# Sigmoid folded into the WKV denominator, R projection moved up, joint root of both norms, 13 routing stages instead of 14

## The edit

The R projection of the next chunk is issued right behind its V projection, no longer behind the output product. ScalarE makes relu(r + 33) early in a chunk and exp(33 - that) from it; VectorE multiplies the denominator by 1 plus this, and the factor is exp(-ln(den e^-14) - 14), with no VectorE pass between logarithm and exponential. The denominator's sum is made ahead of the V product, the numerator's sum behind the denominator. One logarithm and one exponential serve both norms' inverse deviations. Routing subtracts the maximum first and tests the difference, and takes the magnitude in fewer passes.

```diff
+RFLOOR = 33.0
+LOGSHIFT = 14.0
...
             def proj_r(c, buf, first=False):
                 if not first:
-                    pe.wait_ge(S("garg_ready"), c)
+                    pe.wait_ge(S("rtop_ready"), c)
                 project(2, buf, pR, "r_ready")
...
                     ranks(r)
                 if has1:
                     proj_v(c + 1, nxt)
+                    proj_r(c + 1, nxt)
                 if not is0:
                     pe.wait_ge(S("h2T_ready"), c)
                     if planned:
...
                                   start=False, stop=k == TILES - 1)
                 m.then_inc(S("attn_ready"), 1)
-                if has1:
-                    proj_r(c + 1, nxt)
...
-            def inv_std(c, mv, lnv, rstd, moments, logged, ready):
-                act.wait_ge(S(moments), c + 1)
-                act.activation(lnv[:], mv[:, :, 1], ACT.Ln, bias=eps[:, 0:1]).then_inc(S(logged), 1)
-                act.wait_ge(S(logged), c + 1)
-                act.activation(rstd[:], lnv[:], ACT.Exp, scale=-0.5).then_inc(S(ready), 1)
-
-            def std1(c):
-                inv_std(c, mv1, lnv1, rstd1, "moments1_ready", "lnv1_ready", "rstd1_ready")
-
-            def std2(c):
-                inv_std(c, mv2, lnv2, rstd2, "moments2_ready", "lnv2_ready", "rstd2_ready")
-
-            def norm(c, dst, rstd, shift, ready):
-                for k in range(TILES):
-                    m = act.activation(dst[:, k, :], xs[:, bass.ds(c * TILES + k, 1), :], ACT.Identity,
-                                       scale=rstd[:, k:k + 1], bias=shift[:, k:k + 1])
-                m.then_inc(S(ready), 1)
+            def inv_std(done, c1, c2):
+
+                which = slice(0 if c1 is not None else 1, 2 if c2 is not None else 1)
+                if c1 is not None:
+                    act.wait_ge(S("moments1_ready"), c1 + 1)
+                if c2 is not None:
+                    act.wait_ge(S("moments2_ready"), c2 + 1)
+                act.activation(lnv[:, which, :], mv[:, which, :, 1], ACT.Ln, bias=eps[:, 0:1]).then_inc(S("lnv_ready"), 1)
+                act.wait_ge(S("lnv_ready"), done)
+                act.activation(rstd[:, which, :], lnv[:, which, :], ACT.Exp, scale=-0.5).then_inc(S("rstd_ready"), 1)
+
+            def take_x1(c):
+                act.activation(xs[:, bass.ds(c * TILES, TILES), :], til(pAttn[:]), ACT.Copy).then_inc(S("x1_ready"), 1)
 
...
             def step(c, odd=False):
                 is0, has1, has2, has = step_kind(c)
                 buf = par_of(c, odd)
-                if has2:
-                    std1(c + 2)
-                if not is0:
-                    act.wait_ge(S("moments2_ready"), c)
-                    act.activation(xs[:, bass.ds((c - 1) * TILES, TILES), :], til(pAttn[:]), ACT.Copy)\
-                        .then_inc(S("x1_ready"), 1)
-                    std2(c - 1)
                 if has:
                     factors(c, buf, 1)
+                    act.wait_ge(S("r_ready"), c + 1)
+                    act.activation(rtop[:], pR[:], ACT.Relu, bias=rfloor[:, 0:1]).then_inc(S("rtop_ready"), 1)
+                if has2 or not is0:
+                    inv_std(c + 3, c + 2 if has2 else None, None if is0 else c - 1)
+                if not is0:
+                    take_x1(c - 1)
+                if has:
+                    act.wait_ge(S("rtop_ready"), c + 1)
+                    act.activation(rexp[:], rtop[:], ACT.Exp, scale=-1.0, bias=rfloor[:, 0:1]).then_inc(S("rexp_ready"), 1)
                 if has2:
                     norm1(c + 2)
-                if has:
-                    act.wait_ge(S("r_ready"), c + 1)
-                    act.activation(rabs[:], pR[:], ACT.Abs).then_inc(S("rabs_ready"), 1)
-                    act.wait_ge(S("rabs_ready"), c + 1)
-                    act.activation(rexp[:], rabs[:], ACT.Exp, scale=-1.0).then_inc(S("rexp_ready"), 1)
...
                     act.wait_ge(S("den_ready"), c + 1)
-                    act.activation(lden[:], mean[:, 0, :], ACT.Ln).then_inc(S("lden_ready"), 1)
-                    act.wait_ge(S("garg_ready"), c + 1)
-                    act.activation(gfac[:], garg[:], ACT.Exp).then_inc(S("gfac_ready"), 1)
+                    act.activation(lden[:], mean[:, 0, :], ACT.Ln, scale=math.exp(-LOGSHIFT)).then_inc(S("lden_ready"), 1)
+                    act.wait_ge(S("lden_ready"), c + 1)
+                    act.activation(gfac[:], lden[:], ACT.Exp, scale=-1.0, bias=logshift[:, 0:1]).then_inc(S("gfac_ready"), 1)
                 if has1:
...
             def norm2(c, go):
 
-                dve.wait_ge(S("rstd2_ready"), c + 1)
+                dve.wait_ge(S("rstd_ready"), c + 4)
+                dve.wait_ge(S("x1_ready"), c + 1)
                 for t in range(TILES):
-                    m = dve.tensor_scalar(xn2[:, t, :], xs[:, bass.ds(c * TILES + t, 1), :], mv2[:, t, 0:1],
-                                          rstd2[:, t:t + 1], ALU.subtract, ALU.mult)
+                    m = dve.tensor_scalar(xn2[:, t, :], xs[:, bass.ds(c * TILES + t, 1), :], mv[:, 1, t, 0:1],
+                                          rstd[:, 1, t:t + 1], ALU.subtract, ALU.mult)
                     if t == TILES // 2:
                         go()
                 m.then_inc(S("xn2_ready"), 1)
...
             def means(c, buf, go):
                 odds, ov = fac[:, buf, 2, :], fac[:, buf, 3, :]
                 dve.wait_ge(S("facs_ready"), c * 2 + 2)
+                dve.wait_ge(S("states_ready"), c + 1)
+                dve.tensor_tensor(mean[:, 0, :], odds, state[:, 0, 0:CHUNK], ALU.add)\
+                    .then_inc(S("mean_ready"), 1)
+                go()
                 dve.tensor_tensor(ov, odds, pV[:], ALU.mult).then_inc(S("vprods_ready"), 1)
-                go(2)
-                dve.wait_ge(S("vprods_ready"), c + 1)
-                dve.wait_ge(S("states_ready"), c + 1)
-                dve.tensor_tensor(mean, state[:, :, 0:CHUNK], fac[:, buf, 2:4, :], ALU.add).then_inc(S("mean_ready"), 1)
                 go()
-
                 dve.wait_ge(S("mean_ready"), c + 1)
                 dve.wait_ge(S("rexp_ready"), c + 1)
                 dve.scalar_tensor_tensor(mean[:, 0, :], rexp[:], 1.0, mean[:, 0, :], ALU.add, ALU.mult)\
                     .then_inc(S("den_ready"), 1)
                 go()
-
-            ROUTE = 14
+                dve.wait_ge(S("vprods_ready"), c + 1)
+                dve.tensor_tensor(mean[:, 1, :], state[:, 1, 0:CHUNK], ov, ALU.add).then_inc(S("num_ready"), 1)
+                go()
 
             def route(r, k):
 
                 w = window(r)
                 n = w.stop - w.start
                 if k:
-                    dve.wait_ge(S("route_step"), r * ROUTE + k)
+                    dve.wait_ge(S("route_step"), r * STAGES + k)
                 g, part = (0, k + 1) if k < 5 else (1, k - 5)
                 logit, best, pri, chosen = LL[:, g, w, :], top[:, g, w], pick[:, g, w, :], hot[:, g, w, :]
-                logits, d, lm, kp, mg = (t[:, :, w, :] for t in (LL, dif, lim, keep, mag))
-                topb = bc(top[:, :, w], 3, E)
+                d, lm, kp = (t[:, :, w, :] for t in (dif, lim, keep))
                 if part == 0:
                     m = dve.scalar_tensor_tensor(logit, hot[:, 0, w, :], DROP, LL[:, 0, w, :], ALU.mult, ALU.add)
                 elif part == 1:
                     m = dve.tensor_reduce(best, logit, AX_X, ALU.max)
                 elif part == 2:
-                    m = dve.tensor_tensor(eq[:, g, w, :], logit, bc(best, 2, E), ALU.is_equal)
+                    m = dve.tensor_tensor(dif[:, g, w, :], logit, bc(best, 2, E), ALU.subtract)
                 elif part == 3:
-                    m = dve.tensor_tensor(pri, eq[:, g, w, :], bc(prio[:], 1, n), ALU.mult)
+                    m = dve.scalar_tensor_tensor(pri, dif[:, g, w, :], 0.0, bc(prio[:], 1, n), ALU.is_ge, ALU.mult)
                 elif part == 4:
                     m = dve.tensor_reduce(pbest[:, g, w], pri, AX_X, ALU.max)
                 elif part == 5:
                 elif part == 6:
                     dve.tensor_tensor(hots[:, w, :], hot[:, 0, w, :], hot[:, 1, w, :], ALU.add)\
                         .then_inc(S("hots_ready"), 1)
-                    dve.tensor_tensor(d, logits, topb, ALU.subtract).then_inc(S("dif_ready"), 1)
-                    m = dve.scalar_tensor_tensor(mg, logits, -1.0, logits, ALU.mult, ALU.max)
+                    for n_ in range(2):
+                        m = dve.scalar_tensor_tensor(lim[:, n_, w, :], LL[:, n_, w, :], -1.0,
+                                                     bc(top[:, n_, w], 2, E), ALU.mult, ALU.max)
                 elif part == 7:
-                    m = dve.tensor_tensor(lm, mg, topb, ALU.max)
-                elif part == 8:
-                    dve.wait_ge(S("dif_ready"), r + 1)
                     m = dve.scalar_tensor_tensor(kp, lm, -JITTER2, d, ALU.mult, ALU.is_le)
                 m.then_inc(S("route_step"), 1)
 
```

(85 more changed lines are left out.)

## The computation

```python
x = L0_attn_x                                   # (16, 256, 128) float32
h = layernorm(x) * (1 + ca) + sa
# attention: k, v, r = time-mixed h @ Wk.T, Wv.T, Wr.T
y = (e1 * a + e2 * v_t) / (e1 * b + e2)          # per channel, running state a, b
x = x + ga * ((sigmoid(r) * y) @ Wo.T)
h = layernorm(x) * (1 + cb) + sb
logits = h @ gate_w.T                            # 8 experts, 2 are chosen
m, sel = top_k(logits, 2)                        # first: m1, second: m2
mask = (m1 - logits) / maximum(abs(logits), m1) > 0.02      # the same with m2
mult = softmax(where(mask, -inf, logits))[sel]
out = sum_e wte[:, e] * ((silu(h @ w1[e].T) * (h @ w3[e].T)) @ w2[e].T)
x = x + gb * out
```

## Baseline

| What | Value |
|---|---|
| median time | 369.43 us |
| profiled execution: time, span | 369.56 us, 367.8 us |
| busy TensorE, VectorE, ScalarE, GpSimd | 308.0, 263.7, 185.4, 156.6 us |
| 34 to 140 us (106 us): busy TensorE, VectorE, ScalarE | 78.14, 96.26, 83.75 us |
| the same stretch: granted TensorE clock | 0.83 |
| 140 to 366 us (226 us): busy TensorE, VectorE, granted clock | 210.12, 145.61 us, 0.98 |
| second normalization's copy of the output product (L858) | 597 ns each |
| one pass over 128x512 on VectorE (L1095) | 679 ns each |

### Its profile

The page is one execution under the profiler, slowest core; times in us unless marked ns, Lnnn a source line. Parts: engine busy times, 40 slices in busy tenths (PEclk is TensorE's granted clock), DMA queues, the critical chain, the costliest instruction groups (busy, mean ns, idle before and its releaser), DMA issues.

```text
span 367.8 us, 7537 instructions
## 1 busy us (share of the span) xinstructions
PE 308.0 (84%) x1767; PEld 239.1 (65%) x1768; DVE 263.7 (72%) x764; ACT 185.4 (50%) x361; POOL 156.6 (43%) x187
## 2 busy tenths in 40 slices
PE   2838767697775937898999999999999999999970
PEld 2414434363442625776888888888888888888860
DVE  3687987989899997776666665666566656577671
ACT  4357799788978563435333333333333333555540
POOL 2073001047746767765667533333333333333340
PEclk9996998858989667999999999999999999999996
DMA  7599204261167114111223314311111211344951
GB/s 237 182 245 395 103 0 66 49 120 53 51 123 149 53 36 107 56 54 57 64 83 88 96 45 113 87 44 57 43 43 43 58 44 43 99 124 140 281 165 44
DMA packets 29625, 36.22 MB, mean 98 GB/s; under 512 B 4845, under 2 KB 21905, under 8 KB 29344
## 3 DMA queue, kind: packets, MB, share of 16 engines
q1 hardware_dynamic: 22560, 18.87, 18.9%
q0 software_dynamic: 6624, 16.86, 16.7%
q10 hardware_dynamic: 416, 0.20, 0.2%
HBM read 24.27 MB, written 12.09 MB: 99 GB/s over the span
## 4 chain that ended last, share of the span: by engine, by line
PE 60%; DVE 18%; ACT 9%; issue 7%; DMA 2%; POOL 1%; SPq 0%; DVEq 0%; ACTq 0%; POOLq 0%
PE bank L715 17%; PE bank L698 8%; PE bank L699 8%; PE bank L700 8%; PE bank L707 8%; DVE bn L1009 2%; PE bank L649 2%; DVE pmax L1084 2%; PE bank L624 1%; DVE arena L1101 1%; ACT xn L808 1%; PE bank L608 1%; PE bank L544 1%; DMA wmod<-in_wmod 1%; ACT w L901 1%
## 5 line engine op out<-in xcount | busy, mean ns | idle before, releaser
L488 POOL DMA_INDIRECT choice_rows<-arena,X x71 | 70.0, 986 | 111.9 <-ACT arena L953 96.3
L715 PE MATMUL bank<-w,arena 128*128 x568 | 75.5, 276 | 1.8 <-DVE xTl L1346 1.0
L953 ACT ACTIVATE arena<-bank,X 128x128 f32<-128x128 f32 x71 | 26.1, 367 | 93.9 <-PE bank L715 93.9
L715 PEld LDWEIGHTS bank<-w,arena 128*128 128x128 f32 x568 | 69.0, 192 | 3.1 <-issue 3.0
L1344 DVE CAST xTh<-bank 128x128 fp32r<-128x128 f32 x71 | 20.7, 291 | 64.7 <-PE bank L649 63.6
L698 PE MATMUL bank<-w13h,xTh 128*128 x142 | 62.2, 438 | 1.5 <-DVE xTl L1346 1.5
L700 PE MATMUL bank<-w13h,xTl 128*128 x142 | 56.0, 394 | 0.0
L699 PE MATMUL bank<-w,xTh 128*128 x142 | 56.0, 394 | 0.0
L943 ACT ACTIVATE arena<-bank 128x512 f32<-128x512 f32 x71 | 42.3, 598 | 23.6 <-PE bank L700 23.6
L1353 DVE TENSOR_TENSOR arena<-arena,bank 128x512 f32<-128x512 f32 x71 | 48.2, 679 | 2.8 <-ACT arena L943 2.6
L707 PE MATMUL bank<-ident,arena 128*128 128x128 f32 x284 | 42.8, 273 | 1.9 <-DVE arena L1359 1.7
(11 more groups left out here) (184 smaller groups left out, 470.8 us busy)
## 6 DMA issues: line engine op xcount, KB each, us to landing
X<-expert_rows SPq DMA_DIRECT2D x71, 65.0 KB, 1.9
w13h<-in_w POOLq DMA_DIRECT2D x8, 512.0 KB, 8.2
w<-in_w POOLq DMA_DIRECT2D x8, 512.0 KB, 7.6
hrow<-choice_rows SPq DMA_DIRECT2D x7, 512.0 KB, 5.0
w<-in_w SPq DMA_DIRECT2D x1, 2048.0 KB, 12.4
out<-xs SPq DMA_DIRECT2D x7, 256.0 KB, 4.7
choice_rows<-arena,X POOLq DMA_INDIRECT x71, 2.4
expert_rows<-padrow SPq DMA_DIRECT2D x16, 65.0 KB, 7.5
```

Of the source, the lines that this page charges most:

```text
L488: pool.indirect_dma_start(y_d, bass.IndirectOffsetOnAxis(ap=X[b][:, C:C + 1].bitcast(U32), axis=0), yy[b][:], None, bounds_check=2 * TOKEN ...
L715: m = pe.matmul(pY, hhT[b % 2][:, k * P:(k + 1) * P], w2[:, bass.ds(off + k * P, P)], start=k == 0, stop=k == FB - 1)
```

## Expected

Until about 140 us VectorE is busiest, with TensorE's in-order queue close behind on the path; afterwards TensorE alone sets the pace. Chunks 3 to 6 (+8.4 us) and 0, 1, 2, 7 (-5.2 us) make +3 us: 372.5 us, range 363 to 379.

## Measured

Run time went up by 2.4%.

The changed kernel takes 378.6 us (median of 4 runs, 377.41 to 380.33) against 369.73 us of the kernel before (4 runs): ratio 1.0236, 95% interval 1.0157 to 1.0315. It is slower, clear of noise; whether by more than 2% is not settled. Medians are over all runs of a kernel and ratios with their intervals over its fast runs alone (those within 1.5% of its fastest), so a ratio can differ from the quotient of two medians by some tenths of a per cent. The profiled execution has a span of 376.7 us, before it was 367.8 us. The output product's input is ready in the last chunk at 147.23 us (before 139.53 us), and the part after that takes 229.5 us (before 228.3 us): 7.7 of the 8.9 us are lost in the eight chunks.

The account below looks back on a forecast made before the run.

Parts of the forecast that it names:

- TensorE's queue as the path: In the chunks, TensorE's in-order queue is on the path; R's 1.7 to 3.5 us push logits, residual and output product back.
- The saving on VectorE: In the chunks, the 0.69 us exponent pass and waits go: about 1.3 us a chunk, some 10 us if VectorE alone set the pace.
- The price per late chunk: Chunks 3 to 6 each lose 0.6 + 2.5 us on TensorE and absorb about 1 us in slack: +8.4 us.
- chunks 0, 1, 2 and 7, where TensorE has gaps or no such projection, save 1.3 us each: In these four chunks VectorE's saving is kept: 1.3 us each, -5.2 us together.
- the longer idle: Ahead of the V projection, TensorE will also idle longer; no size was given.
- the tail that the sum took as unchanged: After 140 us TensorE alone sets the pace; the change touches only the last routing round, so chunk changes arrive nearly whole.
- The other way it could have ended: In the chunks, the clock stays up, R fits TensorE's gap, most keep VectorE's saving: 362 us; faster had chance 0.32.

## Looking back

### Why the prediction was right in direction and too small in size

The prediction said 372.5 us, with a range up to 379; 378.6 us lies 0.4 us inside its end. That it does owes something to luck, as two errors of opposite sign, told below, went into the sum.

**The main cause.** The change moved the R projection, 1.7 us of TensorE work at the full clock, out of the gap behind the output product and into the path between V projection and logits. With R alone put back the kernel took 364.05 us; with it moved, 378.6 us. All the rest of the change is a gain: 364.05 us against 368.92 us before, ratio 0.9894 (0.9853 to 0.9934). The loss has two parts. The place ahead of the logits is occupied: the kernel with R put back and eight unused products of R's total size in that place took 369.87 us, 5.8 us more. And the gap is longer, so the lower clock level falls on the work behind it: with R left out and the gap open the kernel took 370.8 us, 6.75 us more than with R in the gap, though TensorE did less. In its chunk 1 the idle was 3.73 us instead of 2.10, and V's two pairs took 2.08 and 1.91 us instead of 1.12 and 1.02.

Together that is 12.6 of 14.6 us by the medians. By the ratios it is 5.1 and 5.2 of 12.6 us, and their intervals leave each of these three differences uncertain by 2 to 3 us. So the remaining 2 us are within the noise. The unused products filled six of the seven places, and R itself ran partly at the lower level only in the full change, but no run took these apart. Nor are the two parts independent: filling the gap of the changed kernel with unused products brought it from 378.6 to 367.69 us, 10.9 us, more than the gap cost without R.

**TensorE's queue as the path was right.** The prediction said that nothing separates V projection and logits, so R pushes logits and output product back. VectorE's wait for the logits, absent among its waits before, is 16.9 us in seven chunks, and the projections' lines make a third of the chain that ended last in the chunks.

**The saving on VectorE, some 10 us if VectorE alone set the pace, was not seen in the changed kernel.** The pass that made the exponent and the waits for logarithm and exponential did go, and the kernel with R put back shows what was left of it: 4.9 us by the medians, 3.9 us by the ratio. There VectorE waited 3.4 us for the output product, before 2.1 us, and 3.2 us for the logits, before nothing that its waits list; these 4.5 us more fit most of what is missing.

**The price per late chunk was too high.** The forecast was a loss of 3.1 us less 1 us of slack in chunks 3 to 6, 8.4 us. By the starts of the output product's input (before 61.31 to 126.20 us, after 65.93 to 134.39 us) these four chunks grew from 64.9 to 68.5 us, by 3.6 us. Both terms of the loss were too high and the slack too low. V started 0.3, 0.3, 0.5 and 0.0 us later behind the second norm's transposes, where 0.6 was forecast. From V's start to that of the logits the four chunks grew by 2.0, 2.3, 2.6 and 2.1 us, where 2.5 was forecast. That is 10.0 us together; with 3.6 us of growth, 6.4 us were absorbed and not 4. In chunk 3 the lower level had covered V, the logits (1.72 us) and the residual (1.75 us) before the change already. With the change R ran at the end of that stretch, logits and residual took 0.95 and 1.02 us, and the chunk even got 0.2 us shorter. That VectorE no longer made its own 0.69 us pass fits the larger slack too, but no run took it apart.

**The step that failed: "chunks 0, 1, 2 and 7, where TensorE has gaps or no such projection, save 1.3 us each".** Chunks 0 and 7 saved 1.7 and 0.5 us, but chunks 1 and 2 lost 4.5 and 1.9 us. Their gaps were read at the clock of before. In chunk 2, V ran at the full level (1.13 and 1.02 us) after 2.12 us of idle, with 2.40 us of room behind it. The change lengthened the idle to 3.83 us; V then took 2.08 and 1.91 us and R 1.57 and 1.02 us, and the room was gone. In chunk 1 it was the same: idle of 3.81 us instead of 2.10, and V in 2.08 and 1.58 us instead of 1.12 and 1.02. So these four chunks together lost 4.1 us where a saving of 5.2 us was forecast. The prediction named the longer idle in one sentence and gave it no term in the sum; with R left out and the gap open it measures 6.75 us alone. The sum forecast +3.2 us and the profiled executions differ by 8.9 us; of the 5.7 us between, these chunks make 9.3 us, the late ones -4.8 us, and 1.2 us came after 147 us, as the tail that the sum took as unchanged was that much longer in the profiled execution.

**The other way it could have ended** was the upper clock level throughout, with 362 us. The filler comes near it: four of its six chunks had V and R in 3.5 us, two fell to the lower level and took 5.2 us, and it took 367.69 us. The condition was rightly named, but the time was 6 us too good. R costs 3.6 us in its new place (367.69 - 364.05) even with the gap filled, the two chunks at the lower level included, and the rest of the change brought the kernel only to 364.05 us.

### What to carry to other kernels

Work that an in-order TensorE does in an otherwise idle gap is not free to move. Here it was paid for twice, once in the place where it went and once by the clock of what follows the gap that it left. Before such a move, read the idle time ahead of the next matmuls and what a matmul of that line takes on either level, and price the whole burst behind the gap at the lower one. And when several edits come together, put the one that changes an engine's order back alone: here it hid a gain of 1.1%.

### What was not expected of the hardware

Added work did not slow a kernel down, and may have made it slightly faster. The kernel before with eight unused products of 128 columns ahead of the logits in six chunks took 367.51 us against 368.92 us, ratio 0.9958 (0.9926 to 0.999), with a clock of 0.90 instead of 0.83 from 34 to 140 us; the changed kernel with 16 products in each of six gaps gained 10.9 us. And with less work the kernel became slower: with seven R projections left out it took 370.8 us, against 364.05 us with them in the gap. Nor does the mean clock tell the loss: over 34 to 140 us it is 0.83 before and 0.82 in the changed kernel. What changed is which matmuls it fell on.
